# Attention pairs: routing and norms split into small pieces per head, narrow products set inside wide ones, normalized rows on ScalarE

### What is the reference?

```
h = _layernorm(x) * (1 + ca) + sa
sq, sk = elu(q) + 1, elu(k) + 1
kv = einsum('bhsd,bhse->bhde', sk, v);  k_sum = sk.sum(axis=2)
attn = einsum('bhsd,bhde->bhse', sq, kv) / (einsum('bhsd,bhd->bhs', sq, k_sum)[..., None] + EPS)
x = x + ga * (attn @ Wo.T)
h = _layernorm(x) * (1 + cb) + sb
scores = softmax(h @ router_w.T + expert_bias);  top_w, top_idx = top_k(scores, 4)
x = x + gb * sum over the four of  top_w / sum(top_w) * (silu(h @ gate) * (h @ up)) @ down
```

### What does the change do?

- `heads_out` waits for each chunk of the sum by itself, and no longer for all four first.
- The key sums (8 products of 2 columns) and the logits (8 of 16 columns) are issued one or two at a time between the six wide products of a Q. The key sums come before kvT, and no longer after it.
- The norm statistics and the routing on VectorE, which came in long pieces after the other work of a head, are cut into pieces (`aside`), one or two per head, placed behind the head's sum.
- Normalized rows `(x - mean) * rstd` are made on ScalarE as `rstd * x + nmr`, two chunks a head; VectorE makes only `nmr = -mean * rstd` (128x4). The first pair's rows stay on VectorE.
- The preparation jobs and the statistics move to other heads; the residual of a pair is made a head earlier.
- The gates' rows are read by ScalarE and worked out in pair 0, heads 1 to 9, and no longer in the prologue; `mod_rows` is stored after all weight pieces.
- All 16 sends of a pair now fall two pairs later. After the last head 32 sends are left (6 and 10 of pair 2, 16 of pair 3), where there were 26.

```diff
-            sp.wait_ge(s["misc_ready"], place["col", 0, 3] + 1)
-            load_x(x_res, 0, s["x_res_in"])
...
-        PREPARED_FIRST = {0: ("T", 0), 1: ("T", 1), 2: ("K", 0), 3: ("V", 0), 4: ("K", 1), 5: ("V", 1),
-                          7: ("K", 2), 8: ("V", 2), 9: ("K", 3), 10: ("V", 3)}
-        STATE_AT = {6: 0, 11: 1}
-        ROUTED_AT = {7: ("turn", 0), 8: ("turn", 1), 10: ("logits", 0), 12: ("ranks", 0)}
-        ROUTES = [ROUTED_AT[h] for h in sorted(ROUTED_AT)]
+        PREPARED_FIRST = {0: ("T", 0), 1: ("T", 1), 3: ("K", 0), 4: ("V", 0), 5: ("K", 1), 6: ("V", 1),
+                          9: ("K", 2), 10: ("V", 2), 11: ("K", 3), 12: ("V", 3)}
+        STATE_AT = {7: 0, 13: 1}
+        TURN_AFTER, TURN_FIRST, LOGITS_IN, RANKS_AFTER = 6, 8, 9, 12
+        ROUTES = [("turn", 0), ("turn", 1), ("logits", 0), ("ranks", 0)]
 
         def jobs_first(j, h):
 
-            return [(PREPARED_FIRST[h][0], j + 1, PREPARED_FIRST[h][1])] if j + 1 < PAIRS and h in PREPARED_FIRST else []
+            turn = [("turn", j - 1, 1)] if j >= 1 and h == TURN_FIRST else []
+            return turn + ([(PREPARED_FIRST[h][0], j + 1, PREPARED_FIRST[h][1])] if j + 1 < PAIRS and h in PREPARED_FIRST else [])
+
+        def job_within(j, h):
+
+            if j + 1 < PAIRS and h in STATE_AT:
+                return [("ks", j + 1, STATE_AT[h])]
+            return [("logits", j - 1, 0)] if j >= 1 and h == LOGITS_IN else []
 
         def jobs_after(j, h):
 
-            states = [(kind, j + 1, STATE_AT[h]) for kind in ("kvT", "ks")] if j + 1 < PAIRS and h in STATE_AT else []
-            routes = [(ROUTED_AT[h][0], j - 1, ROUTED_AT[h][1])] if j >= 1 and h in ROUTED_AT else []
-            return states[:1] + fold_at(j, h) + states[1:] + routes
-
-        PROLOGUE = [("col", 0, 0), ("col", 0, 1), ("T", 0, 0), ("T", 0, 1), ("gate", 0, 0), ("gate", 0, 1), ("col", 0, 2), ("col", 0, 3),
-                    ("K", 0, 0), ("V", 0, 0), ("K", 0, 1), ("V", 0, 1), ("kvT", 0, 0), ("ks", 0, 0),
-                    ("K", 0, 2), ("V", 0, 2), ("K", 0, 3), ("V", 0, 3), ("fold", 0, 0, 0), ("kvT", 0, 1), ("ks", 0, 1),
+            states = [("kvT", j + 1, STATE_AT[h])] if j + 1 < PAIRS and h in STATE_AT else []
+            routes = [("turn", j - 1, 0)] if j >= 1 and h == TURN_AFTER else [("ranks", j - 1, 0)] if j >= 1 and h == RANKS_AFTER else []
+            return states + fold_at(j, h) + routes
...
-                if n == 7:
-                    sp.wait_ge(s["gates"], 1)
-                    sp.dma_start(mod_rows, gate_rows).then_inc(s["modrow_out"], 16)
+                if n == 3:
+                    sp.wait_ge(s["misc_ready"], place["col", 0, 3] + 1)
+                    load_x(x_res, 0, s["x_res_in"])
...
+            def key_sums(j, b, part=0, parts=1):
+
+                if part == 0:
+                    pe.wait_ge(s["sk_f"], PC * j + 2 * (b + 1))
+                    begin("ks", j, b)
+                dst = bank("ks", j, b)
+                for i in range(2 * KVH * part // parts, 2 * KVH * (part + 1) // parts):
+                    g, n = i // 2, i % 2
+                    last = pe.matmul(dst[:, 2 * g:2 * g + 2], kt[:, n, g * D:(g + 1) * D], ones_f[:], start=(n == 0), stop=(n == 1))
+                if part == parts - 1:
+                    last.then_inc(s["misc_ready"], 1)
...
-            def Q(j, h):
+            def Q(j, h, between=lambda n: None):
+
                 g = j * H + h
                 if j == 0:
                     pe.wait_ge(s["wst_lo"], 4 * (h // 4) + 2)
@@ -551,20 +562,27 @@
                 if g >= 2:
                     pe.wait_ge(s["sq_f"], g - 1)
                 hd = slice(h * D, (h + 1) * D)
+                dst = ps_q[:, h % 2, :]
                 for k in range(KT):
-                    last = product(ps_q[:, h % 2, :], wq_hi[:, k, hd], wq_lo[:, k, hd], hT_hi[j % 2][:, k, :], hT_lo[j % 2][:, k, :],
-                                   k == 0, k == KT - 1)
-                last.then_inc(s["q_ready"], 1)
+                    pe.matmul(dst, wq_hi[:, k, hd], hT_hi[j % 2][:, k, :], start=(k == 0), stop=False)
+                    between(3 * k)
+                    pe.matmul(dst, wq_hi[:, k, hd], hT_lo[j % 2][:, k, :], start=False, stop=False)
+                    between(3 * k + 1)
+                    last = pe.matmul(dst, wq_lo[:, k, hd], hT_hi[j % 2][:, k, :], start=False, stop=(k == KT - 1))
+                    if k == KT - 1:
+                        last.then_inc(s["q_ready"], 1)
+                    between(3 * k + 2)
 
             def heads_out(j, h):
 
                 g = j * H + h
                 pe.wait_ge(s["sq_lo"], g + 1)
                 pe.wait_ge(s["kvwo"], j * H + 2 * (h // 2) + 2)
-                if g:
-                    pe.wait_ge(s["acc_done"], 3 * g)
-                    pe.wait_ge(s["d3_scaled"], g)
                 for c in range(PC):
+                    if g and c < 3:
+                        pe.wait_ge(s["acc_done"], 3 * g - 2 + c)
+                    elif g:
+                        pe.wait_ge(s["d3_scaled"], g)
                     r_hi, r_lo = (r[:, (h // 2) % 2, c // 2, h % 2, :] for r in (kvwo_hi, kvwo_lo))
                     tok = slice(c * P, (c + 1) * P)
                     last = product(ps_d[:, c, 0:W2], sq_hi[:, h % 2, tok], sq_lo[:, h % 2, tok], r_hi, r_lo, True, True)
...
+                    small = job_within(j, h)
+                    if small and small[0][0] == "ks":
+                        Q(j, h + 2, lambda n: key_sums(j + 1, small[0][2], n, 3 * KT))
+                    elif small:
...
+                        Q(j, h + 2, lambda n: logits(j - 1, n, 3 * KT))
...
+            def rows_normal(x, c, rstd, nmr, done):
+
+                act.activation(x[:, c, :], x[:, c, :], ACT.Identity, bias=nmr[:, c:c + 1], scale=rstd[:, c:c + 1]).then_inc(done, 1)
+
+            def ln1_rows(j, first):
+                act.wait_ge(s["ln1_nmr"], j)
+                for c in range(first, first + 2):
+                    rows_normal(x_ln1, c, rstd1, nmr1, s["xn_ready"])
+
+            def ln2_rows(j, first):
+                act.wait_ge(s["ln2_nmr"], j + 1)
+                act.wait_ge(s["x1_out"], j * 16 + 16)
+                for c in range(first, first + 2):
+                    rows_normal(x_res, c, rstd2, nmr2, s["h2_n"])
...
+                    if j and h in (5, 6):
+                        ln2_rows(j - 1, 2 * h - 10)
+                    if j + 2 < PAIRS and h in (8, 9):
+                        ln1_rows(j + 2, 2 * h - 16)
...
+                ln2_rows(PAIRS - 1, 2 * i)
...
+            def ln1_shift(j):
                 dve.wait_ge(s["ln1_rstd"], j + 1)
+                dve.scalar_tensor_tensor(nmr1[:], mv[:, :, 0], -1.0, rstd1[:], ALU.mult, ALU.mult).then_inc(s["ln1_nmr"], 1)
...
+            def aside(j, h):
+
+                i = j - 1
+                if j == 0 and 1 <= h <= 9:
+                    gate_part(h - 1)
+                if j and h == 2:
+                    ln2_stats(i, 0, 2)
+                if j and h == 3:
+                    ln2_stats(i, 2, PC)
+                    ln2_spread(i)
+                if j and h == 5:
+                    ln2_shift(i)
+                if j + 2 < PAIRS and h == 4:
+                    ln1_stats(j + 2, 0, 2)
+                if j + 2 < PAIRS and h == 5:
+                    ln1_stats(j + 2, 2, PC)
+                    ln1_spread(j + 2)
+                if j + 2 < PAIRS and h == 7:
+                    ln1_shift(j + 2)
+                if j and h == 10:
+                    choices(i)
+                if j and h == 11:
+                    one_hot(i)
+                if j and h == 12:
+                    chosen(i)
+                if j and h == 13:
+                    counted(i)
+                    shares(i)
+                if j and h == 14:
+                    gates_sent(i)
+                if j and h == 15:
+                    slots(i)
...
-            SENT_AT = {13: (0, 2), 14: (2, 2), 15: (4, 2)}
-            SENT_LATER = {0: (6, 2), 3: (8, 1), 4: (9, 1), 5: (10, 2), 6: (12, 1), 7: (13, 1), 10: (14, 1), 11: (15, 1)}
+                if j:
+                    pool.wait_ge(s["h2_n"], j * PC)
+                inverse_root(rstd2, s["ln2_rstd"])
+
+            SENT_AT = {2: (0, 2), 3: (2, 2), 5: (4, 2), 7: (6, 1), 8: (7, 1), 9: (8, 1), 10: (9, 2), 11: (11, 1), 12: (12, 2), 13: (14, 2)}
...
-                    if j and h in SENT_AT:
-                        scatter(j - 1, *SENT_AT[h])
-                    if j >= 2 and h in SENT_LATER:
-                        scatter(j - 2, *SENT_LATER[h])
+                        inverse_root(rstd1, s["ln1_rstd"])
+                    if j and 7 <= h < 7 + PC:
+                        h2_made(j - 1, h - 7)
+                    if j >= 2 and h in SENT_AT:
+                        scatter(j - 2, *SENT_AT[h])
             add3(PAIRS - 1, H - 1)
-            scatter(PAIRS - 2, 6, 2)
+            scatter(PAIRS - 2, 0, 6)
             ln2_rstd(PAIRS - 1)
             for c in range(PC):
```

(163 more changed lines are left out.)

85 lines of the change are left out of this document (27 added, 58 removed).

### Where does the old version spend its time?

How to read it: one execution, slowest core, us unless ns; L and a number is a source line. 1 busy time by engine, 2 the same in 40 slices (tenths; PEclk the granted TensorE clock), 3 DMA queues, 4 the chain that set the end, 5 groups by cost and what they waited for, 6 DMA issues and landing times.

```text
span 771.3 us, 13890 instructions
## 1 busy us (share of the span) xinstructions
PE 602.9 (78%) x3384; PEld 509.3 (66%) x3385; DVE 442.1 (57%) x1158; ACT 391.5 (51%) x870; POOL 451.0 (58%) x639
## 2 busy tenths in 40 slices
PE   5696899998898798899786962304999999999920
PEld 2375787786687676778675852203888898898810
DVE  4615566666847566646568678594444444444417
ACT  4334765577544376455375738142555555555510
POOL 0323555346544287554489747772778788788840
PEclk9979998999978899889899996555999999999965
DMA  6201221502001011001018603853567666676659
GB/s 210 88 28 57 68 82 40 194 1 69 1 1 55 0 59 49 30 8 70 16 44 289 216 32 119 233 189 102 86 100 112 101 110 112 100 112 107 103 117 359
DMA packets 57886, 74.70 MB, mean 97 GB/s; under 512 B 7208, under 2 KB 45352, under 8 KB 57840
## 3 DMA queue, kind: packets, MB, share of 16 engines
q1 hardware_dynamic: 43248, 54.71, 22.5%
q0 software_dynamic: 14592, 19.44, 15.6%
HBM read 43.64 MB, written 30.49 MB: 96 GB/s over the span
## 4 chain that ended last, share of the span: by engine, by line
PE 28%; DMA 23%; POOL 16%; DVE 15%; issue 10%; ACT 6%; POOLq 2%; SPq 1%; DVEq 0%; ACTq 0%
DMA ys_dram<-y_sb,y_home 20%; POOL xs_dram L1377 6%; PE ps_m L473 3%; PE ps_q L473 3%; PE ps_m L534 3%; PE ps_m L475 3%; PE ps_m L474 3%; POOL sq_lo L1328 3%; DVE qe L1092 2%; PE ps_q L474 2%; ACT qe L791 2%; PE ps_q L475 2%; PE ps_d L473 2%; ACT qe L793 2%; PE ps_d L475 2%
## 5 line engine op out<-in xcount | busy, mean ns | idle before, releaser
L1328 POOL TENSOR_TENSOR sq_lo<-qe,sq_hi 128x512 fp32r<-128x512 f32 x64 | 82.4, 1287 | 117.9 <-ACT sq_hi L706 117.8
L1447 POOL DMA_INDIRECT ys_dram<-y_sb,y_home x80 | 126.2, 1578 | 30.3 <-issue 29.9
L473 PE MATMUL ps_d<-kvwo,sq_hi 128*128 128x258 f32 x256 | 82.1, 321 | 34.2 <-DVE wst L1116 21.4
L1092 DVE SCALAR_TENSOR_TENSOR qe<-ps_q,bq_sb,qe 128x512 f32<-128x512 f32 x64 | 48.1, 751 | 80.1 <-ACT qe L793 80.1
L473 PEld LDWEIGHTS ps_d<-kvwo,sq_hi 128*128 128x128 f32 x256 | 53.4, 209 | 46.0 <-issue 34.1
L475 PE MATMUL ps_d<-kvwo,sq_lo 128*128 128x258 f32 x256 | 78.0, 305 | 0.0
L474 PE MATMUL ps_d<-kvwo,sq_hi 128*128 128x258 f32 x256 | 77.8, 304 | 0.0
L1377 POOL DMA_INDIRECT xs_dram<-x_sb,pair_slots x64 | 68.0, 1062 | 15.2 <-issue 12.9
L813 ACT ACTIVATE d<-ps_d,rn 128x256 f32<-128x256 f32 x60 | 28.5, 475 | 85.8 <-DVE rn L1104 85.0
L925 DVE TENSOR_TENSOR xT_lo<-ps_d,xT_hi 128x256 fp32r<-128x256 f32 x80 | 34.0, 425 | 65.9 <-ACT xT_hi L706 65.8
L473 PE MATMUL ps_q<-gu_hi,xT_hi 128*128 x160 | 66.2, 414 | 0.0
(11 more groups left out here) (205 smaller groups left out, 1840.5 us busy)
## 6 DMA issues: line engine op xcount, KB each, us to landing
xt<-xs_dram SPq DMA_DIRECT2D x80, 136.5 KB, 2.5
gu_raw<-w_gu SPq DMA_DIRECT2D x16, 448.0 KB, 9.2
x_sb<-x_in SPq DMA_DIRECT2D x8, 512.0 KB, 4.0
ys_dram<-wst SPq DMA_DIRECT2D x16, 256.0 KB, 3.0
y_all<-ys_dram SPq DMA_DIRECT2D x16, 256.0 KB, 6.2
dn_raw<-w_down SPq DMA_DIRECT2D x16, 224.0 KB, 4.5
xs_dram<-filler SPq DMA_DIRECT2D x17, 136.5 KB, 3.2
wst<-wqT SPq DMA_DIRECT2D x8, 256.0 KB, 3.2
```

The lines of the kernel that those rows point to most:

```text
L473: pe.matmul(dst, l_hi, r_hi, start=first, stop=False)
L1092: dve.scalar_tensor_tensor(qe[:, g % 2, :], ps_q[:, g % 2, :], bq1_sb[:, g % H:g % H + 1], qe[:, g % 2, :], ALU.add, ALU.max).then_inc(s[" ...
L1328: pool.tensor_tensor(sq_lo[:, g % 2, :], qe[:, g % 2, :], sq_hi[:, g % 2, :].bitcast(F32), ALU.subtract).then_inc(s["sq_lo"], 1)
L1447: pool.indirect_dma_start(ys_dram[(place - 2) % SUMS], bass.IndirectOffsetOnAxis(y_home[:, r:r + 1], 0), y_sb[:, r, :], None, bounds_check ...
```

### How long did it take before?

| what | value |
| --- | --- |
| measured median of 3 | 768.67 us |
| profiled execution, own time | 773.07 us |
| its span | 771.3 us |
| PE busy | 602.9 us (78%) |
| DVE / ACT / POOL busy | 442.1 / 391.5 / 451.0 us |
| window 0 to 70 us (prologue) | PE busy 50.47 us, PEclk 0.90 |
| window 430 to 500 us (end of pair 3, its routing) | PE busy 36.02 us, POOL busy 47.83 us |
| window 500 to 700 us (expert tiles) | PE busy 164.61 us, PEclk 0.91 |
| indirect send of a row block (L1377) | x64, mean 1062 ns |

### What happened to the run time?

Run time went down by 7.1%.

The changed kernel takes 715.4 us (711.0 to 716.4, 4 runs) against 767.8 us; the ratio is 0.9293, with a 95% interval of 0.9244 to 0.9341. That is 52 us less, where 33 were forecast, and outside the predicted range of 720 to 756 us.

The account below looks back on a forecast made before the run. TensorE, busy 315.88 of 360 us, was taken to set the pace. Waits -11 and -7, clock -16, prologue -2 and late sends +3 sum to -33 us, from 768.67 to about 736; range 720 to 756 in 8 of 10.

Parts of the forecast that it names:

- The waits: Four pairs: TensorE's waits for VectorE's sum and kvT's low part shrink, saving 11 and 7 us.
- half of 22.4 us of waits for the sum: Before `heads_out`: TensorE waits 14.1 and 8.3 us for VectorE's sum; half taken as saved, 11 us.
- 7 of 8.4 for kvT's low part: Ahead of the key sums: TensorE waits 8.4 us; issuing key sums before kvT saves 7.
- The clock: Four pairs: some 65 of 360 us at the lower clock cost about 28 us; 16 are saved.
- the interleaving of narrow products with wide ones: Logits and key sums, ahead of most clock drops, now lie between wide products; basis for saving 16 of 28 us.
- Rows on ScalarE: Four normalized rows, 2.68 us in one piece ahead of a head's sum, leave VectorE; part of the 11 us.
- The wait by chunk: `heads_out` starts on the sum's first chunk; counted within the 11 us, with no size of its own.
- the 11 us: Waits for a head's sum: saving from rows off VectorE, cutting other long pieces and starting `heads_out` on the first chunk.
- The prologue: Before the head steps: loses some VectorE work, -2 us.
- The tail: After the last head: six more sends, two thirds fitting into GpSimd's wait for the last norm, +3 us.
- The way to the other side: Heads 0.3 us longer (19 us over 64), clock drops persist, late sends +8: near 778 us; slower by over 1%, 0.04.

### Why the direction was right and the size wrong

**Where the head steps are bound.** The prediction took TensorE as the engine that sets the pace of the four pairs, and its waits and clock as what to save. That held: of 56.8 us between the two profiled executions, 55.4 lie in the head steps, 27.1 of them less busy time at a higher clock (0.91 to 0.98) and 28.3 less idle time.

**The main cause.** Two orders of work gave most of the gain, and neither changes an amount of work. First, VectorE's norm and routing work now stands right behind a head's sum, in small pieces, and no longer behind the jobs, where it delayed the next head's sum and with it the release of the accumulators that TensorE writes next. With long pieces back behind the jobs the kernel took 735.8 us instead of 715.4. The same long pieces right behind the sum took 723.7 us, so some 12 of the 20 us are the place and some 8 the length, the latter with an uncertainty of about its own size. The two parts depend on each other: small pieces put behind the jobs took 736.1 us, no less than long ones there, with 10.0 us of waits for the sum and 11.3 for the routing's mask, which then came late. TensorE's waits for the sum went from 29.7 to 3.6 us with the change, and stay at 3.6 with long pieces at the new place. Second, the key sums stand ahead of the kvT products: this move alone, in the kernel before, took 18.6 us off the head steps (395.8 to 377.2) and brought 758.1 us where the kernel before took 772.5. Behind kvT, the 16 matmuls of 2 columns waited for kvT's low part. At one such place TensorE stopped for 2.49 us, the granted clock fell from 1.00 to 0.50 in the stop, and the 16 matmuls took 3.58 us; with the key sums first, the stop there was 1.01 us, the clock stayed at 1.00 and they took 1.84. This move was not undone in the changed kernel, so its share of the 52 us is not measured there: it lies within the 24 us that were left of the gain when the pieces, the interleaving and the wait by chunk were all put back (748.1 us).

**The waits: the term was too small.** The prediction took half of 22.4 us of waits for the sum, and 7 of 8.4 for kvT's low part, 18 us in all. Here a step failed: idle time fell by 28.3 us. The prediction counted a stretch of 340 us and missed 7 us of such waits outside it, and the half was a guess, where 26.1 of 29.7 us went. A piece behind the sum is hidden by slack: in the changed kernel VectorE stands idle for 65.3 us, waiting for ScalarE, ahead of 48 of its 64 elu steps (which finish a head's queries and come next behind the piece), and with 2.85 us of normalized rows there the kernel was no slower.

**The clock: the size was too small and the credit went to the wrong part.** This is the second step that failed, and the larger one. The estimate that the lower clock cost 28 us was of the right size; the prediction gave back 16 of them, because it expected kvT's narrow products and the rank products to keep the drops. They mostly did not: 27.1 us of busy time went. It also credited the interleaving of narrow products with wide ones. With these products in one piece again, the changed kernel took 721.9 us, 6.5 more, and in the kernel before, interleaving brought 1.5 us over moving the key sums alone (756.6 against 758.1), less than the intervals are wide. What took the rest of the busy time were the two orders: the key sums ahead of kvT, alone, took off 12.5 us, and long pieces behind the jobs brought 7.7 back, where narrow products in one piece brought 6.2. The same two orders also made the idle time, 6.1 and 14.8 us, so the terms for waits and clock were not independent. A stop is not the only thing the clock fell at: with the narrow products in one piece it fell in five places where TensorE was busy throughout, to 0.55 to 0.79 in stretches of 6 us, against one such place in the changed kernel.

**Rows on ScalarE: no part of the gain.** The prediction read four rows of 2.68 us ahead of a head's sum as the pattern of the waits. The pattern was right and the remedy was not the move to ScalarE: with the rows on VectorE again, at the new place, the kernel took 714.2 us.

**The wait by chunk** was forecast as a part of the 11 us. With one wait for the whole sum the kernel took 717.4 us, 2 more, which is not clear of the noise.

**The prologue** gave 5.8 us in the profiled runs and not 2. TensorE's 6.4 us of waits for the key's low part, ahead of the first kvT, are gone. No run put the gates' work back into the prologue, so what took them away stays open.

**The tail** cost 6.8 us and not 3. Six more sends were left after the last head, and the prediction let two thirds of them hide in the time in which GpSimd waits for the last norm. That wait was only 2.3 us long. From the last head's fourth chunk to the inverse root it took 12.1 us instead of 8.9, two more sends behind the norm added 2.3, and the rest is spread over the last 16 sends.

**The way to the other side** was small pieces that lengthen every head, with the clock dropping all the same. Neither came: the granted clock of the head steps was 0.98, and behind the small pieces VectorE still waits 1.0 us for ScalarE ahead of a mean elu step. A new wait did come, for GpSimd's low part of the queries, from 3.6 to 14.1 us, and is now the largest of the head steps. What follows from its removal was not tried.

### What carries over to other kernels?

Where one engine both releases the accumulators of the engine that sets the pace and does side work, put the side work right behind the release and not ahead of it; for long pieces the place was worth 12 us here. Cutting them up brought some 8 more at the good place and nothing at the bad one, and moving rows to another engine brought nothing at the good place. Where their inputs allow it, put narrow products ahead of the product whose result is waited for, so that they never stand alone behind a stop: this order brought 18.6 us of head steps, interleaving with wide products some 2 to 6. When waits and low clock stand at the same spots, forecast them as one term.

### What was not expected of the hardware?

The clock held through narrow products for a while when the stream had no stop: with the key sums in one piece behind Q, the 16 matmuls took 1.68 us and products of kvT stayed at 0.11 us for 2.5 us more, before steps went to 0.21. In the kernel before, after a stop behind kvT, the same 16 took 3.58 us and the next step 0.22. In the same kernel with the key sums in one piece, steps of 512 columns were 0.23 us just ahead of the key sums, at a granted clock of 1.00 (2.4 GHz), and 0.43 behind the fall, at 0.50 (1.2 GHz). The Trainium skill, page "TensorE: Matmul & The Clock Gate", section "Wait — 56ns, not 53.3ns?", has back-to-back matmuls of 512 columns at 215.7 and 426.7 ns; the trace agrees at the lower level and lies some 17 ns above at the higher one (six in a row took 1.40 us, 0.233 each), and here the trace decides.

Four such rows on VectorE took 1.68 us in one place, where GpSimd did nothing for the last two thirds of the time (the changed kernel with rows on VectorE, at 179.95 us), and 3.17 in another, where GpSimd was at work almost without a break. From the timeline of the kernel before:

```profile
204.65 3.17 DVE L1127 TENSOR_SCALAR x_sb<-x_sb,mv,rstd 128x256 f32<-128x256 f32 x4
204.87 1.31 POOL L1328 TENSOR_TENSOR sq_lo<-qe,sq_hi 128x512 fp32r<-128x512 f32 x1 [1.98 <-ACT sq_hi L706]
206.14 0.78 POOL L1335 TENSOR_TENSOR wst<-wst,d 128x256 f32<-128x256 f32 x1
206.89 0.78 POOL L1359 TENSOR_TENSOR x_sb<-x_sb,rows 128x256 f32<-128x256 f32 x1
```

An operation on only 128x4, `nmr`, shows the same pattern. It took 0.15 us in the changed kernel, where GpSimd stood still, and 1.26 us with the small pieces behind the jobs, where GpSimd had begun an operation of 1.28 us 0.04 us earlier; both ended within 0.02 us.

On ScalarE the 28 rows of the change took 585 to 604 ns each, always alike:

```profile
L799 ACT ACTIVATE x_sb<-x_sb,nmr,rstd x28: 585/590/604, 51.7 to 424.1; 128x256 f32<-128x256 f32 x28
```

The Trainium skill, page "Trainium Architecture — The Big Picture", section "What this means for kernel authors", says that VectorE and GpSimd share a port pair to SBUF which one of them holds alone. VectorE's times above agree with that; no run here took GpSimd's work away beside them, so it is not shown as the cause.
